# Projecting edge keys and values in the neighbour-sum stage of a four-layer graph network, and gathering one joint row an edge in the last layer

**Profile.** How to read it: one execution, slowest core, us unless ns; L and a number is a source line. 1 busy time by engine, 2 the same in 40 slices (tenths; PEclk the granted TensorE clock), 3 DMA queues, 4 the chain that set the end, 5 groups by cost and what they waited for, 6 DMA issues and landing times. The chain is left out here.

```text
span 22293.3 us, 376543 instructions
## 1 busy us (share of the span) xinstructions
PE 13865.4 (62%) x97116; PEld 12661.5 (57%) x97116; DVE 13158.8 (59%) x44848; ACT 6581.7 (30%) x18377; POOL 13788.2 (62%) x14201
## 2 busy tenths in 40 slices
PE   3222322247777677776444457777678888888887
PEld 1111011137777577775333347777678888888887
DVE  4222422238888588887111138888757777777775
ACT  0000000015555355554000015555423333333332
POOL 4777477746666466664777726666445555555554
PEclk7555555569999788898555558888888888888887
DMA  0000000022222422124211132212321111111113
GB/s 11 2 2 2 11 2 2 2 35 49 48 48 49 42 49 48 48 48 46 51 51 51 51 32 48 47 47 47 35 41 41 41 41 41 41 41 41 41 41 34
DMA packets 565859, 804.95 MB, mean 36 GB/s; under 512 B 354446, under 2 KB 387560, under 8 KB 564708
## 3 DMA queue, kind: packets, MB, share of 16 engines
q0 software_dynamic: 453888, 747.18, 16.1%
q1 hardware_dynamic: 111076, 50.16, 1.8%
HBM read 765.68 MB, written 30.75 MB: 36 GB/s over the span
## 5 line engine op out<-in xcount | busy, mean ns | idle before, releaser
L1490 DVE CUSTOM_DVE_ANT_0 e_junk<-e_spread_ps,e_far 128x512 bf16<-128x512 f32 x3648 | 2476.8, 689 | 1124.9 <-PE e_spread_ps L1412 993.7
L1288 POOL DMA_INDIRECT e_krow<-in_edge_attr,e_idx x1824 | 1772.7, 972 | 2040.0 <-PE e_row_ps L1377 1295.3
L419 POOL DMA_INDIRECT e_rows<-table,e_idx x1824 | 1795.0, 984 | 1298.2 <-issue 549.8
L1412 PE MATMUL e_spread_ps<-ident,e_score 128*128 128x128 f32 x14592 | 2455.1, 302 | 37.8 <-DVE e_gmax L1490 37.7
L419 POOL DMA_INDIRECT e0b_rows<-table,e0b_idx x1824 | 1769.8, 970 | 1136.8 <-issue 535.7
L419 POOL DMA_INDIRECT e0f_rows<-table,e0f_idx x1824 | 1801.7, 988 | 1071.6 <-issue 544.6
L965 POOL DMA_INDIRECT e_rows<-h_rows,e_idx x1824 | 1777.6, 975 | 733.8 <-issue 476.5
L1288 POOL DMA_INDIRECT e_vrow<-in_edge_attr_n,e_idx x1824 | 1722.4, 944 | 555.8 <-issue 490.3
L206 POOL DMA_INDIRECT by_target<-t_send,t_pos x1620 | 1568.2, 968 | 736.4 <-issue 449.7
L206 POOL DMA_INDIRECT by_source<-s_send,s_pos x1620 | 1566.9, 967 | 736.2 <-issue 446.7
L1412 PEld LDWEIGHTS e_spread_ps<-ident,e_score 128*128 128x128 f32 x14592 | 1977.8, 158 | 67.2 <-DVE e_gmax L1490 67.1
(11 more groups left out here) (405 smaller groups left out, 37694.4 us busy)
## 6 DMA issues: line engine op xcount, KB each, us to landing
e0f_rows<-table,e0f_idx POOLq DMA_INDIRECT x1824
e0b_rows<-table,e0b_idx POOLq DMA_INDIRECT x1824
e_rows<-h_rows,e_idx POOLq DMA_INDIRECT x1824
e_rows<-table,e_idx POOLq DMA_INDIRECT x1824
e_krow<-in_edge_attr,e_idx POOLq DMA_INDIRECT x1824
e_vrow<-in_edge_attr_n,e_idx POOLq DMA_INDIRECT x1824
by_target<-t_send,t_pos POOLq DMA_INDIRECT x1620
by_source<-s_send,s_pos POOLq DMA_INDIRECT x1620
```

The source lines that it names most:

```text
L419: nc.gpsimd.indirect_dma_start(rows[:, r, j, :], None, table[:, :], bass.IndirectOffsetOnAxis(ap=idx[:, r, j:j + 1], axis=0)).then_inc(s_r ...
L1288: nc.gpsimd.indirect_dma_start(ring[:, r % 2, j, :], None, t[:, :], bass.IndirectOffsetOnAxis(ap=idx[:, r, j:j + 1], axis=0)).then_inc(s[r ...
L1412: mm = pe.transpose(spread_ps[:, h % 2, j * P:(j + 1) * P], score[:, r % 2, j, h:h + 1].to_broadcast([P, P]), const["ident"][:, :])
L1490: nc.vector.tensor_tensor_reduce(junk[:, h % 2, :], spread_ps[:, h % 2, :], far[:, r % 2, :], 1.0, -2 * FAR, ALU.add, ALU.max, gmax[:, h:h ...
```

**Old kernel.**

| what | before |
|---|---|
| time, median of 3 runs | 22,301.83 us (22,288.9 to 22,307.78) |
| profiled execution, span | 22,293.3 us |
| busy: PE / DVE / ACT / POOL | 13,865.4 / 13,158.8 / 6,581.7 / 13,788.2 us |
| neighbour sum, first to last gather issued | 10,583.6 to 12,925.8 us |
| granted TensorE clock, slices 20 to 23 of 40 | 0.5 of full speed |
| granted TensorE clock, slices 31 to 39 of 40 | 0.8, and 0.7 in the last |

**Reference program.**

```python
# layer 1: plain sum over the neighbours
neigh_sum = segment_sum(h[src], dst, num_segments=N)
h_NN = sum(h, axis=0)[None, :] - neigh_sum
x = x + (h_NN / max(norm(h_NN), EPS)) @ W.T + b

# layer 3: attention of a node (src) over its edges; 8 heads of 16
q = (h @ Wq.T + bq).reshape(n, 8, 16)
k = (k_edges @ Wk.T + bk).reshape(e, 8, 16)      # k_edges = edge_attr_128
v = (v_edges @ Wv.T + bv).reshape(e, 8, 16)      # v_edges = edge_attr_128_n2
score = einsum('ehd,ehd->eh', q[src], k) * SCALE
w = softmax of score over the edges of each src
x = x + segment_sum(v * w, src) @ Wo.T + bo
```

**Modification.** In the neighbour-sum stage, SyncE also loads the raw edge rows in order, 512 a chunk (403 chunks; one goes with each group); TensorE turns and projects them, ScalarE copies the turned rows and the products, and SyncE stores a table `kv_rows` of 264 floats an edge: the key, then eight values of 16, each followed by a one. The last layer gathers one such row an edge, through a ring of four groups, and no longer turns, projects or copies edge rows. Messages are multiplied straight from the gathered row.

```diff
+KVW = D + D + 8
+NKV = -(-E // GE)
+KVP = NKV // U
+KVX = NKV - KVP * U
-def sum_edges(nc, const, tag, slots, group_block, table, acc):
+def sum_edges(nc, const, tag, slots, group_block, table, acc, keys, values, wk, wv, kv):
...
+        raw = sb("raw", [P, 2, 2, G, D])
+        turned = sb("turned", [P, 2, G * P])
+        both = sb("both", [P, 2, G, KVW])
...
+        turn_ps = pb("turn_ps", [P, 2, 512])
+        proj_ps = pb("proj_ps", [P, 2, 512])
...
             @block.sync
...
+                def load(c, r, tail):
+                    if not (isinstance(c, int) and c < 2):
+                        sp.wait_ge(s_turn, c * 2 - 2)
+                    for t, a in ((0, keys), (1, values)):
+                        sp.dma_start(raw[:, r % 2, t, :, :], a[chunk_rows(c, tail), :].rearrange("(p j) d -> p j d", j=G)
+                                     ).then_inc(s_raw[r % 2], 16)
+
+                def store(c, r, tail):
+                    sp.wait_ge(s_taken, c * 2 + 2)
...
+                    sp.dma_start(kv[chunk_rows(c, tail), :].rearrange("(p j) d -> p j d", j=G), both[:, r % 2, :, :]
+                                 ).then_inc(s_both[r % 2], 16)
...
             @block.scalar
...
+                def turned_copy(c, r):
+                    for t in range(2):
+                        act.wait_ge(s_turn, c * 2 + (t + 1))
+                        nc.scalar.copy(turned[:, t, :], turn_ps[:, t, :]).then_inc(s_turned, 1)
+
+                def take(c, r):
+                    act.wait_ge(s_proj, c * 2 + 1)
+                    if not (isinstance(c, int) and c < 2):
+                        act.wait_ge(s_both[r % 2], (c - r) * (16 // 2) + (r // 2) * 16)
+                    nc.scalar.copy(both[:, r % 2, :, 0:D], proj_ps[:, 0, :].rearrange("p (j d) -> p j d", j=G)).then_inc(s_taken, 1)
+                    act.wait_ge(s_proj, c * 2 + 2)
+                    nc.scalar.copy(both[:, r % 2, :, D:KVW].rearrange("p j (h c) -> p j h c", h=8)[:, :, :, 0:16],
+                                   proj_ps[:, 1, :].rearrange("p (j h c) -> p j h c", j=G, h=8)).then_inc(s_taken, 1)
+
+                def group(k, r, first, last, chunk, tail):
                     if not first:
                         act.wait_ge(s_rows[r], (k - r) * (16 * G // U))
                     nc.scalar.copy(idx[:, r, :], slot[:, bass.ds(k * G, G), 1]).then_inc(s_idx, 1)
-                groups_loop(act, index)
+                    if chunk:
+                        turned_copy(chunk_of(k, r, last), r)
+                        take(chunk_of(k, r, last), r)
+                chunks_loop(act, group)
 
             @block.tensor
             def _(pe):
+                def turn(c, r):
+                    for t in range(2):
+                        if t == 0:
+                            pe.wait_ge(s_raw[r % 2], (c - r) * (32 // 2) + (r // 2 + 1) * 32)
+                        if not (isinstance(c, int) and c == 0):
+                            pe.wait_ge(s_turned, c * 2 + (t - 1))
+                        for j in range(G):
+                            mm = pe.transpose(turn_ps[:, t, j * P:(j + 1) * P], raw[:, r % 2, t, j, :], const["ident"][:, :])
+                        mm.then_inc(s_turn, 1)
+
+                def project(c, r):
+                    for t, w in ((0, wk), (1, wv)):
+                        pe.wait_ge(s_turned, c * 2 + (t + 1))
+                        if not (isinstance(c, int) and c == 0):
+                            pe.wait_ge(s_taken, c * 2 + (t - 1))
+                        for j in range(G):
+                            mm = pe.matmul(proj_ps[:, t, j * D:(j + 1) * D], turned[:, t, j * P:(j + 1) * P], w[:, :],
+                                           start=True, stop=True)
+                        mm.then_inc(s_proj, 1)
...
+                def group(k, r, first, last, chunk, tail):
+                    if chunk:
+                        turn(chunk_of(k, r, last), r)
+                    add_up(k, r, first)
+                    if chunk:
+                        project(chunk_of(k, r, last), r)
+                chunks_loop(pe, group)
...
-def attention_edges(nc, const, tag, slots, group_block, keys, values, wk, wv, queries, shift, acc):
+def attention_edges(nc, const, tag, slots, group_block, kv, queries, shift, acc):
...
-        krow = sb("krow", [P, 2, G, D])
-        vrow = sb("vrow", [P, 2, G, D])
+        rows = sb("rows", [P, U, G, KVW])
...
                 def gather(k, r, first, last):
                     pool.wait_ge(s_idx, k + 1)
-                    if not (first and r < 2):
-                        pool.wait_ge(s_row_ps, k * 2 - 2)
+                    if not first:
+                        pool.wait_ge(s_msg, k + (1 - U))
                     pool.sem_inc(s_past, 1)
-                    for t, ring, s in ((keys, krow, s_krow), (values, vrow, s_vrow)):
-                        for j in range(G):
-                            nc.gpsimd.indirect_dma_start(
-                                ring[:, r % 2, j, :], None, t[:, :],
-                                bass.IndirectOffsetOnAxis(ap=idx[:, r, j:j + 1], axis=0)).then_inc(s[r % 2], 16)
+                    for j in range(G):
+                        nc.gpsimd.indirect_dma_start(
+                            rows[:, r, j, :], None, kv[:, :],
+                            bass.IndirectOffsetOnAxis(ap=idx[:, r, j:j + 1], axis=0)).then_inc(s_rows[r], 16)
...
                 def group(k, r, first, last):
+                    act.wait_ge(s_z, k + 1)
+                    nc.scalar.activation(w[:, :, :], z[:, :, :], ACT.Exp).then_inc(s_w, 1)
                     if not last:
                         index(k + U, r)
-                    act.wait_ge(s_z, k + 1)
-                    nc.scalar.activation(w[:, :], z[:, :, :].rearrange("p j h -> p (j h)"), ACT.Exp).then_inc(s_w, 1)
                     if not (last and r + 2 >= U):
-                        for step in (key_rows, turned, value_rows, key_copy, value_copy):
-                            step(k + 2, (r + 2) % U)
+                        turned(k + 2, (r + 2) % U)
...
-                    between = {0: key_rows, 1: turn, 2: value_rows, 3: project_keys, 5: ask}
+                    between = {1: turn, 5: ask}
...
-                    if later:
-                        project_values(k + 2, r2)
...
                 def products(k, r):
                     dve.wait_ge(s_query_ps, k + 1)
-                    dve.wait_ge(s_key, k + 1)
-                    nc.vector.tensor_tensor(prod[:, :], query_ps[:, :], key[:, :], ALU.mult).then_inc(s_prod, 1)
+                    dve.wait_ge(s_rows[r], (k - r) * (16 * G // U) + 16 * G)
+                    nc.vector.tensor_tensor(prod[:, :].rearrange("p (j d) -> p j d", j=G), query_ps[:, :].rearrange("p (j d) -> p j d", j=G),
+                                            rows[:, r, :, 0:D], ALU.mult).then_inc(s_prod, 1)
```

More of the change, by code:

```diff
@@ L948, in sum_edges, with chunk_rows, chunks_loop, chunk_of @@
         s_hot, s_sum, s_add = sem("hot"), sem("summed"), sem("added")
+        s_raw, s_both = [sem(f"raw_loaded{n}") for n in range(2)], [sem(f"both_stored{n}") for n in range(2)]
+        s_ones, s_turn, s_turned = sem("ones_set"), sem("edges_turned"), sem("edges_t_copied")
+        s_proj, s_taken = sem("projected"), sem("projections_copied")
+        def chunk_rows(k, last):
+            return slice(E - GE, E) if last else bass.ds(k * GE, GE)
+        def chunks_loop(engine, body):
+            for r in range(U):
+                body(r, r, True, False, True, False)
+            with engine.Fori(1, KVP) as i:
+                for r in range(U):
+                    body(i * U + r, r, False, False, True, False)
+            with engine.Fori(KVP, NG // U - 1) as i:
+                for r in range(U):
+                    body(i * U + r, r, False, False, False, False)
+            for r in range(U):
+                body(NG - U + r, r, False, True, r < KVX, r == KVX - 1)
+        def chunk_of(k, r, last):
+            return KVP * U + r if last else k
         with nc.Block() as block:
@@ L954, in _ @@
                              slots[0:SLOTS, :].rearrange("(g p j) f -> p g (j f)", p=P, j=G)).then_inc(s_slot, 16)
+                def load(c, r, tail):
[6 more added lines that the diff above has]
+                    sp.wait_ge(s_taken, c * 2 + 2)
+                    if tail:
+                        for n in range(2):
+                            sp.wait_ge(s_both[n], 16 * ((c + 1 - n) // 2))
+                    sp.dma_start(kv[chunk_rows(c, tail), :].rearrange("(p j) d -> p j d", j=G), both[:, r % 2, :, :]
+                                 ).then_inc(s_both[r % 2], 16)
+                load(0, 0, False)
+                for r in range(U):
+                    load(r + 1, (r + 1) % U, False)
+                    store(r, r, False)
+                with sp.Fori(1, KVP - 1) as i:
+                    for r in range(U):
+                        load(i * U + r + 1, (r + 1) % U, False)
```

(89 more changed lines are left out.)

**Forecast.** GpSimd's gathers were taken to bound the neighbour sum, and VectorE, with TensorE in its loop, the last layer. 22,302 + 3,300 - 500 gave 25,100 us, range 24,000 to 26,000.

**After the run.** Run time went up by 14.8%.

The changed kernel takes 25,597.87 us (median of 3 runs, 25,579.91 to 25,605.05) against 22,301.83 before: a ratio of 1.1477, 95% interval 1.1457 to 1.1498. The profiled execution spans 25,578.2 us, 3,284.9 more than before.

| stretch | before, us | after, us | difference |
|---|---|---|---|
| neighbour sum, first to last gather issued | 2,342.2 | 5,720.5 | +3,378.3 |
| from there to the last layer's first gather | 3,346.3 | 3,287.7 | -58.6 |
| last layer, first gather to first spread | 17.5 | 8.2 | -9.3 |
| last layer, first to last spread | 5,855.0 | 5,832.3 | -22.7 |
| all else | | | -2.8 |

The account below looks back on a forecast made before the run.

Parts of the forecast that it names:

- 13.3 us a group and +3,300 us: Neighbour sum: each gather waits for the previous group's sum and projections, 13.3 us against 5.15, over 403 chunks about +3,300 us.
- the 0.6 us put for the semaphores: Neighbour sum: an estimate of about 0.6 us a group for semaphores, within the 13.3 us.
- The forecast's way to the other side: Neighbour sum: index copies run ahead, gathers stay overlapped; sum +200 us, last layer -900, near 21,600 us; faster had 0.04.
- the last layer would give back 500 us: Last layer's edge loop: about half of VectorE's 993.7 us wait for spread scores comes back, -500 us.
- GpSimd was not last: Last layer: GpSimd loses half its gathers, but was not last in the 13.00 us period; no size given.

**Why the prediction was right on the whole and wrong on the last layer.**

The kernel became 3,296 us slower, 22,302 to 25,598; forecast were 25,100, in a range of 24,000 to 26,000.

**The main cause: the order of ScalarE's program leaves one gather in flight.** In the neighbour sum ScalarE copies the indices of group k, then the turned rows and the products of chunk k, then the indices of group k+1. The products are issued by TensorE behind the sum of group k, which waits for that group's rows. So the gather of group k+1 waits for the whole round of group k: 13.49 us in the trace instead of 5.15, and the stage grew from 2,342 to 5,720 us. With only the index copies moved three groups ahead, and all the added work kept, the stage took 2,497 us and the kernel 22,390 us: 3,223 us of the stage's growth of 3,378 went with that order, 155 stayed with the added work. That ScalarE's queue is strictly first in, first out stands in the Trainium skill (TensorE: Matmul & The Clock Gate, section "Architectural detail: the array is 16× 32×32, not 1× 128×128": "ACT/DVE are strict FIFO"). The trace agrees: a 0.20 us index copy stood behind copies that it does not need, and GpSimd waited 3,702 us for it.

**The size of it.** Forecast were 13.3 us a group and +3,300 us, from the flight of one group's gather (6.35 us before, 6.42 after), its sum (2.07 and 2.04), two projections (3.5 together; 3.66 from the first one's start to the last take's), the last take and the index copy. The stage grew by 3,378. In the round read, the clock did not rise within the two projections, 1.91 us each. No row shows the 0.6 us put for the semaphores; the trace shows 1.06 us from the start of the index copy, itself 0.20, to the first gather. The forecast's way to the other side, index copies that run ahead, was to add 200 us and give back 900, near 21,600 us in all; that kernel is the one of 22,390 us, where the sum cost 155 us more and the last layer, at 5,836 us, gave back 19.

**The step that failed: the last layer would give back 500 us.** It gave 23 (5,855 to 5,832 us from first to last spread score), and this step is nearly all of what the total missed. It took half of VectorE's wait of 994 us for the spread scores as the gain. But at the same clock that wait does not hang on the removed products. In the kernel before, the groups that ran wholly at 2.4 GHz took 11.89 us, with 1.40 us of that wait in each. Of the changed loop only one group ran so; with four unread products a group in TensorE's idle stretch 110 did, and took 11.77 us with 1.61 us of the wait, and with eight 359 did, and took 11.90 us with 1.56. So the removal is worth 0.12 us a group by the better of the two, some 55 us over 456 groups (an estimate from these means).

What the step also left out is the clock. Without the sixteen products on edge rows TensorE sits idle for longer ahead of each look-up (1,283 us in all instead of 877), and TensorE ran at 1.2 GHz for longer, 5.1 us a group in the mean instead of 2.6: the granted clock of the stage fell from 0.90 to 0.80. VectorE's wait for the spread scores did fall by 238 us, but its wait for the look-up rose by 201, from 388 to 589 us. With eight unread products a group the clock was 0.97 and the stage took 5,606 us in the profiled execution, 226 less than in the changed kernel. That is what the low clock costs there, and not the worth of the removal: the old loop paid for its clock too, with 12.85 us a group in the mean against 11.89 at 2.4 GHz. That a loop in which TensorE waits in each pass can fall back to 1.2 GHz in each is also what the Trainium skill tells, for a wait on a DMA (TensorE: Matmul & The Clock Gate, "HAM oscillation — how this bites in real kernels"). The trace agrees for a wait on VectorE: in the changed kernel 454 of 455 groups hold a stretch at 1.2 GHz, before the change 341 of 455.

**Was it the copies or the gathers?** With TensorE's removed instructions put back as unread ones, and the four copies and the second gather still gone, the last layer took 5,856 us, against 5,855 before the change. That GpSimd was not last there was right, and ScalarE's copies were not last either.

**What stays open.** Even at a clock of 0.97 VectorE waits 865 us for spreads and 419 us for look-ups; which order of the loop would end these waits was not tried. Which of TensorE's idle stretches lets the clock fall is not known: with four unread products the idle time ahead of the look-ups was 877 us, as before the change, but the clock 0.83 and not 0.90. With eight, one of four executions took 25,642 us, no less than the changed kernel; its last layer was not traced, so whether the gain comes in every execution is open. Between the two stages the changed kernel is 59 us shorter, 42 of them in a gather whose code is unchanged; the cause is not known.

**What to carry to other kernels.**

When work is added to an engine that also feeds a prefetch ring, look at where it stands in that engine's order: an index copy behind a wait for the same group's result turns a ring of four into one gather in flight, and the added work's own cost (155 us here) is small beside that. When work is taken off TensorE, first see in passes at the same clock whether the engine that paces the loop waited for that work: here such passes took 11.89 us with it and 11.77 without most of it. Then price the waits that remain at the clock that is left, as it fell from 0.90 to 0.80 here.

**What the runs showed of the hardware.**

TensorE's unread work can make a loop faster: eight f32 products a group, in an idle stretch, raised the granted clock from 0.80 to 0.97 and took 226 us off 5,832 in the profiled execution; four raised it to 0.83 and took nothing off (5,836 us). Not every stretch at 1.2 GHz costs time: of two groups with four products, one with a short stretch right behind its look-up took 11.76 us and one with a longer stretch 13.49, against 11.77 without. One f32 product of 128x128 shows as two instructions and a transpose of the same size as one, 1.06 against 0.60 us for four at 2.4 GHz.
